# First attention with fp32 scores over 32-row tiles in four PSUM banks, normalisation on ScalarE, and a reordered expert mixture

## The diff under test

First attention: q and k are transposed in fp32 (4 transposes into one bank, no stacks of high and low halves). ScalarE copies k, and copies q twice with a scale of 1 or 0 for each row (even or odd heads), so that 32 rows hold two heads of which one is zeroed. Scores are 8 fp32 matmuls of 32 rows by 256 columns, in four row tiles that write four banks. The two normalisations of a tile move from VectorE to ScalarE (scale and bias per row; VectorE computes the bias). The attention's products with v are issued in two groups, each of two column tiles. GpSimd and ScalarE preparations for later blocks move from the last slots to slots 13 to 20, and their loads from ScalarE's queue to SyncE's.

Mixture: units go by expert and then half; 6 units are gathered ahead instead of 3, with 8 buffers; a unit's additions wait only for those of the expert before; the lists of the first four experts are taken before the second four are finished; Gelu's table is asked for early.

```diff
-                def scores(t, q, g):
-                    if g < 2:
-                        if later(t, 1):
-                            pe.wait_ge(sc_d, t * 4 + (g - 1))
-                    else:
-                        pe.wait_ge(sc_d, t * 4 + (g - 1))
-                    r = 64 * (g % 2)
-                    for j in range(4):
-                        h = head(g, j)
-                        last = pe.matmul(SC[g % 2][:, j * P:(j + 1) * P], kS[r:r + 64, q, h // 2, :],
-                                         qS[r:r + 64, q, h // 2, :], start=True, stop=True)
-                    last.then_inc(sc_p, 1)
...
+                        pe.wait_ge(pair_d, t + 1)
+                        if later(t, 1):
+                            pe.wait_ge(sc_d, t * ROWS)
+                        for c in range(C):
+                            for r in range(ROWS):
+                                last = pe.matmul(SC[r][:, c * 2 * P:(c + 1) * 2 * P], kT[32 * r:32 * r + 32, q, c, :],
+                                                 qP[32 * r:32 * r + 32, q, c, :, :].rearrange("p b t -> p (b t)"), start=True, stop=True)
+                                if c == C - 1:
+                                    last.then_inc(sc_p, 1)
...
-                def attend(t, q, g):
-
-                    pe.wait_ge(sc_d, t * 4 + (g + 1))
-                    for j in range(4):
-                        last = pe.matmul(O[32 * j:32 * j + 32, g * P:(g + 1) * P], v1[:, q, 4 * g + j, :],
-                                         sc[:, g, j, :], start=False, stop=True, skip_group_check=True)
+                def attend(t, q, rows_of):
+                    pe.wait_ge(sc_d, t * ROWS + (max(rows_of) + 1))
+                    for g in range(4):
+                        for r in rows_of:
+                            last = pe.matmul(O[32 * r:32 * r + 32, g * P:(g + 1) * P], v1[:, q, 4 * g + r, :],
+                                             sc[:, r, g, :], start=False, stop=True, skip_group_check=True)
                     return last
...
+                        for n in range(2 * C):
+                            last = pe.transpose(QK[:, n * P:(n + 1) * P], qk[:, q, n * P:(n + 1) * P], k.ident[:, :])
+                        last.then_inc(qkT_p, 1)
...
-                        for h in range(H // 2):
-                            last = pe.transpose(TK[:, :].bitcast(fp16)[:, h * P:(h + 1) * P],
-                                                stack[:, q, 1, 2 * h:2 * h + 2, :, :].rearrange("p h n d -> p (h n d)"), k.ident16[:, :])
-                        last.then_inc(kS_p, 1)
```

ScalarE, and the bias that VectorE computes for it:

```diff
+                        act.activation(xn[:, q, :], k.x[:, bass.ds(t, 1), :].squeeze(1), ACT.Identity, bias=drop[:, q, 0:1],
+                                       scale=rstd[:, q, 0:1]).then_inc(xn_d, 1)
...
+                        queries = QK[:, 0:D].rearrange("p (c t) -> p c t", c=C)
+                        for b in range(2):
+                            act.activation(qP[:, q, :, b, :], queries, ACT.Identity, bias=none[:, :], scale=parity[:, b:b + 1])
+                        act.activation(kT[:, q, :, :], QK[:, D:2 * D].rearrange("p (c t) -> p c t", c=C), ACT.Copy).then_inc(pair_d, 1)
+                        act.activation(qT[:, q, :, :], queries, ACT.Copy).then_inc(qT_d, 1)
...
-                        act.activation(kS[:, q, :, :], TK[:, :].bitcast(fp16).rearrange("p (h t) -> p h t", t=P), ACT.Copy).then_inc(kS_d, 1)
...
+                        dve.tensor_scalar(drop[:, q, 0:1], mv[:, q, 0:1], rstd[:, q, 0:1], -1.0, ALU.mult, ALU.mult).then_inc(drop_d, 1)
```

The mixture:

```diff
-    AHEAD_OF = 3
-    RING = 4
+    AHEAD_OF = 6
+    RING, YRING = 8, 4
+    BETWEEN = 20
...
         def unit(u):
-            return u // E, u % E
+            return u % HALVES, u // HALVES
...
                     pool.wait_ge(y_d, u + 1)
-                    if u >= 1:
-                        pool.wait_ge(scatter_s, u * PART * 16)
+                    if half == 0 and e > 0:
+                        for other in range(HALVES):
+                            pool.wait_ge(added[other], e * PART * 16)
...
+                act.activation(warm[:, :], k.eps[:, :], ACT.Gelu)
...
+                for c in range(SLOT_LO):
+                    low(0, c)
+                high(0)
+                for c in range(BETWEEN):
+                    low(1, c)
+                take(0)
+                for c in range(BETWEEN, SLOT_LO):
+                    low(1, c)
+                high(1)
+                take(1)
```

More of the change, by code:

```diff
@@ L264, in prepare_pool @@
                   channel_multiplier=1).then_inc(s.consts, 1)
+    block = k.block16[:, :].rearrange("p (e g) -> p e g", e=E)
+    before = k.before16[:, :].rearrange("p (e g) -> p e g", e=E)
+    if i == 14:
         pool.wait_ge(s.consts, 3)
-        block = k.block16[:, :].rearrange("p (e g) -> p e g", e=E)
-        before = k.before16[:, :].rearrange("p (e g) -> p e g", e=E)
         for m in (block, before):
@@ L281, in prepare_pool @@
                 pool.memset(k.units[:, n, m:m + 1], (m + 1) * 4.0 ** (1 - n)).then_inc(s.units, 1)
[L282 to L285, removed]
+    if i in (17, 18):
+        c = i - 17
         pool.wait_ge(s.w_hi, 2)
         for whole in (k.w, k.w_g):
-            for c in range(C):
-                pool.tensor_scalar(whole[:, c, :], whole[:, c, :], WS, None, ALU.mult).then_inc(s.w_whole, 1)
-    if i == 31:
+            pool.tensor_scalar(whole[:, c, :], whole[:, c, :], WS, None, ALU.mult).then_inc(s.w_whole, 1)
+    if i == 19:
         pool.wait_ge(s.w_whole, 2 * C)
@@ L313, in prepare_act @@
             act.activation(split[:, 0, :, :], whole[:, :, :], ACT.Copy, scale=WS).then_inc(s.w_hi, 1)
+    if i == 16:
         act.activation(k.b_part[:, 0, :], k.b_all[:, :], ACT.Copy).then_inc(s.b_hi, 1)
-    if i == 32:
+    if i == 18:
+        act.wait_ge(s.bias, 3)
+        act.wait_ge(s.b_hi, 1)
+        act.activation(k.bias[0:1, :], k.b_part[0:1, 0, :], ACT.Copy).then_inc(s.rows, 1)
+    if i == 29:
         act.wait_ge(s.b_rest, 1)
         act.activation(k.b_part[:, 1, :], k.b_rest[:, :], ACT.Copy).then_inc(s.b_hi, 1)
-        act.wait_ge(s.bias, 3)
+    if i == 30:
         act.wait_ge(s.b_hi, 2)
-        act.activation(k.bias[0:1, :], k.b_part[0:1, 0, :], ACT.Copy).then_inc(s.rows, 1)
         act.activation(k.bias[32:33, :], k.b_part[32:33, 1, :], ACT.Copy).then_inc(s.rows, 1)
+    if i == TILES:
         act.wait_ge(s.b_rest, 2)
@@ L359, in linear_attention @@
         qk = sb("qk", [P, 2, 2 * D])
-        stack = sb("stack", [P, 2, 2, H, 4, HD], fp16)
-        qS = sb("qS", [P, 2, H // 2, P], fp16)
-        kS = sb("kS", [P, 2, H // 2, P], fp16)
         qT = sb("qT", [P, 2, C, P])
-        sc = sb("sc", [P, 4, 4, P])
+        kT = sb("kT", [P, 2, C, P])
+        qP = sb("qP", [P, 2, C, 2, P])
+        sc = sb("sc", [P, ROWS, 4, P])
         outT = sb("outT", [P, 2, 4, P])
@@ new lines, in linear_attention @@
+        (w_loaded, wo_loaded, w_hi, w_lo, consts, cfill, dfill, x_first, x_next, x_loaded) = (sem(n) for n in (
+            "w_loaded", "wo_loaded", "w_hi", "w_lo", "consts", "cfill", "dfill", "x_first", "x_next", "x_loaded"))
+        (stats_d, mv_d, veps_d, rstd_d, drop_d, xn_d, xT_p, xT_d, xlo_d, qk_p, v_p, relu_d, v_d, feat_d, qkT_p, pair_d, qT_d,
+         sc_p, sc_d, st_p, kv_p, kvm_d, state_d, out_p, outT_d, o2_p, den_d, rden_d, o_d, oT_p, oT_d, olo_d, y_p,
+         x1_d, stats2_d, mv2_d, veps2_d, rstd2_d, drop2_d, xn2_d, x2T_p, x2T_d, x2lo_d, lg_p, lg_d, x1_s, xn2_s) = (
+            sem(n) for n in (
+                "stats_d", "mv_d", "veps_d", "rstd_d", "drop_d", "xn_d", "xT_p", "xT_d", "xlo_d", "qk_p", "v_p", "relu_d",
+                "v_d", "feat_d", "qkT_p", "pair_d", "qT_d", "sc_p", "sc_d", "st_p", "kv_p", "kvm_d", "state_d", "out_p",
+                "outT_d", "o2_p", "den_d", "rden_d", "o_d", "oT_p", "oT_d", "olo_d", "y_p", "x1_d", "stats2_d", "mv2_d",
+                "veps2_d", "rstd2_d", "drop2_d", "xn2_d", "x2T_p", "x2T_d", "x2lo_d", "lg_p", "lg_d", "x1_s", "xn2_s"))
@@ L405, in _ @@
                                  x_view[:, g * XCHUNK:(g + 1) * XCHUNK, :]).then_inc(x_loaded, 16)
+                prepare_loads(k, pre, sp, window, w1t, w2t)
                 def slot(i, p):
+                    t, q = i - 2, p
+                    if active(t):
+                        sp.wait_ge(xn2_d, t + 1)
+                        sp.dma_start(rows[bass.ds(t * P, P), 0:D], xn2[:, q, :]).then_inc(xn2_s, 16)
                     t, q = i - 1, (p + 1) % 2
@@ L411, in slot @@
                         sp.dma_start(x_base[bass.ds(t * P, P), :], x1[:, q, :]).then_inc(x1_s, 16)
[L412 to L414 removed]
+                looped(sp, slot, 1, LOOPS, TILES + 1, 4, 2)
                 sp.wait_ge(w_loaded, 48)
@@ L462, in _ @@
                 dve.memset(v1[:, :, :, HD:2 * HD], 1.0).then_inc(dfill, 1)
-                dve.memset(stack[:, :, :, :, 3, :].rearrange("p q n h d -> p (q n) h d"), 0.0).then_inc(dfill, 1)
```

(114 more changed lines are left out.)

308 lines of the change are left out of this document (108 added, 200 removed).

## What the kernel has to compute

```python
x = x + linear_attention(layernorm(x))       # causal, features elu+1, running state over tokens
x = x + mixture(layernorm(x))                # 8 experts, 256-256-256, at most 512 tokens each
x = x + windowed_attention(layernorm(x))
x = x + mixture(layernorm(x))

# linear attention
q = elu(x @ wq) + 1; k = elu(x @ wk) + 1; v = x @ wv
for each token: S += k^T v; z += k; out = (q S) / (q z + 1e-6)
y = out @ wo
# mixture
probs = softmax(x @ gate_w.T)
keep  = those tokens chosen by a 0.9 threshold, at most 512 per expert by rank
y     = sum over experts of score * (gelu(x @ w1[e].T) @ w2[e].T)
```

## Baseline

| | |
|---|---|
| median of 3 runs | 1127.64 us (1125.21 to 1128.99) |
| the profiled execution | 1126.15 us, span 1124.3 us |
| mean granted TensorE clock | 0.878 |
| busy: TensorE matmul, VectorE, ScalarE, GpSimd | 800.3, 683.8, 442.8, 437.8 us |
| HBM read, written | 33.98 MB, 28.05 MB |

### Its profile

How to read it: one execution, slowest core, us unless ns; L and a number is a source line. 1 busy time by engine, 2 the same in 40 slices (tenths; PEclk the granted TensorE clock), 3 DMA queues, 4 the chain that set the end, 5 groups by cost and what they waited for, 6 DMA issues and landing times. The chain is left out here.

```text
span 1124.3 us, 23492 instructions
## 1 busy us (share of the span) xinstructions
PE 800.3 (71%) x7463; PEld 547.0 (49%) x7494; DVE 683.8 (61%) x2570; ACT 442.8 (39%) x1069; POOL 437.8 (39%) x638
## 2 busy tenths in 40 slices
PE   3699999999999610376753899999999970047753
PEld 2466565656566400355641555555565550046642
DVE  4578878787877777811113777777777757771110
ACT  3345454555555210021113566666666640002110
POOL 2132111111111430167753555556555542026774
PEclk9989999999999855599886899999999995558998
DMA  5320000000000000034445122222222210013553
GB/s 187 127 96 30 20 28 19 28 23 23 23 23 24 25 14 0 15 70 79 81 61 180 59 64 67 72 70 77 71 74 72 72 49 9 0 30 62 81 84 49
DMA packets 63453, 62.93 MB, mean 56 GB/s; under 512 B 14483, under 2 KB 56854, under 8 KB 63382
## 3 DMA queue, kind: packets, MB, share of 16 engines
q1 hardware_dynamic: 45718, 39.61, 11.0%
q0 software_dynamic: 12288, 17.05, 9.3%
q10 hardware_dynamic: 5376, 5.40, 1.4%
HBM read 33.98 MB, written 28.05 MB: 55 GB/s over the span
## 5 line engine op out<-in xcount | busy, mean ns | idle before, releaser
L451 POOL TENSOR_TENSOR la_veps<-la_mv,eps 128x1 f32<-128x1 f32 x32 | 8.2, 256 | 272.0 <-DVE la_mv L584 272.0
L598 DVE TENSOR_TENSOR la_sc<-bank,la_causal 128x512 f32<-128x512 f32 x128 | 84.7, 682 | 6.4 <-PE bank L705 6.1
L206 PE MATMUL bank<-la_w,la_xT 128*128 128x256 f16 (+1 forms) x384 | 69.8, 332 | 6.6 <-DVE la_xT L518 6.6
L713 PE MATMUL bank<-la_sc,la_v 128*32 128x128 f32 x1024 | 56.1, 292 | 19.4 <-DVE la_sc L598 16.7
L1175 DVE TENSOR_SCALAR ma_y<-bank,ma_rows 128x256 f32<-128x256 f32 x32 | 14.0, 480 | 90.4 <-PE bank L1044 90.4
L1175 DVE TENSOR_SCALAR mb_y<-bank,mb_rows 128x256 f32<-128x256 f32 x32 | 14.0, 479 | 89.3 <-PE bank L1044 89.3
L1326 POOL TENSOR_TENSOR wa_vw<-wa_kw,wa_nw 128x640 f32<-128x640 f32 x32 | 40.9, 1277 | 63.2 <-DVE wa_nw L1439 63.2
L951 POOL DMA_INDIRECT out_dram<-mb_y,index x32 | 51.0, 1594 | 23.4 <-issue 9.1
L951 POOL DMA_INDIRECT middle<-ma_y,index x32 | 51.0, 1593 | 22.7 <-DVE ma_y L1175 10.9
L939 POOL DMA_INDIRECT ma_rows<-rows_a,index x32 | 32.1, 1004 | 67.5 <-DVE index L1166 58.7
L939 POOL DMA_INDIRECT mb_rows<-rows_b,index x32 | 31.9, 998 | 67.7 <-DVE index L1166 58.6
(11 more groups left out here) (363 smaller groups left out, 2507.2 us busy)
## 6 DMA issues: line engine op xcount, KB each, us to landing
wa_kw<-knear SPq DMA_DIRECT2D x32, 320.0 KB, 2.8
middle<-la_x SPq DMA_DIRECT2D x32, 128.0 KB, 1.7
rows_a<-la_xn SPq DMA_DIRECT2D x32, 128.0 KB, 1.7
out_dram<-wa_x SPq DMA_DIRECT2D x32, 128.0 KB, 2.1
rows_b<-wa_xn SPq DMA_DIRECT2D x32, 128.0 KB, 1.7
x_sb<-in_x_dram SPq DMA_DIRECT2D x7, 512.0 KB, 8.2
x_sb<-middle SPq DMA_DIRECT2D x7, 512.0 KB, 8.1
knear<-wa_qk SPq DMA_DIRECT2D x32, 80.0 KB, 1.6
```

The source lines that it names most:

```text
L206: last = pe.matmul(out, x[:, n, c, :], w[:, m, c, :], start=((n, m, c) == terms[0]), stop=((n, m, c) == terms[-1] and not after))
L598: dve.tensor_tensor(sc[:, g, :, :], SC[g % 2][:, :].rearrange("p (h t) -> p h t", t=P), causal[:, :].unsqueeze(1).broadcast_to([P, 4, P]), ...
L713: last = pe.matmul(O[32 * j:32 * j + 32, g * P:(g + 1) * P], v1[:, q, 4 * g + j, :], sc[:, g, j, :], start=False, stop=True, skip_group_ch ...
```

## Timing with the edit

The kernel now needs 0.64% less time.

The changed kernel takes 1120.32 us (median of 9 runs, 1115.3 to 1123.36); the kernel before takes 1127.64 us beside it. The ratio is 0.9936, 95% interval 0.992 to 0.9952: 7 us faster, where 30 were forecast. The profiled execution has a span of 1118.3 us and a mean granted clock of 0.877.

The account below looks back on a forecast made before the run. TensorE was taken to bind the first attention (busy 91.4 us of 100) and GpSimd the mixtures. Savings of 16 us over 32 tiles and 14 us in both mixtures gave 1098 us, range 1070 to 1128.

Parts of the forecast that it names:

- 16 us saved in the first attention: First attention: TensorE's lighter sum and fewer waits were to take 0.5 us off each of 32 tiles.
- 14 in the two mixtures: Mixtures: six more gathers in GpSimd's idle time save about 6 us, fewer waits 1 more; 7 us each.
- The failed step: First attention: VectorE loses some 1.7 us a tile, ScalarE a little, so most of TensorE's 0.9 us waits go.
- The term put at nothing: Moved preparations for later blocks: counted as zero, since they leave a tail but load the middle.
- the way described for the first attention: First attention: TensorE's sum about -0.2 us a tile plus most of 0.9 us of waits gone, -0.5 us a tile.
- TensorE's sum: First attention, per tile: -2.47 + 0.4 (transposes) + 1.7 (scores) + 0.2 (products with v), about -0.2 us.
- the 2.47 us removed: First attention, TensorE per tile: 16 fp16 stack transposes (1.24 us) and 16 fp16 score matmuls (1.23 us) taken off.
- The way to a slower kernel: First attention: fp32 row tiles don't overlap, scores 4.2 us, tile about 2.3 longer, kernel 1187 us; slower by over 0.3%: 0.11.
- The term that was mis-sized: Mixture: GpSimd's first addition won't come much earlier, since TensorE still makes the second list before the first unit.

## Looking back

### Why the prediction was wrong

The forecast was 1098 us, from 16 us saved in the first attention and 14 in the two mixtures. The time was 1120.3 us; the range of 1070 to 1128 held it, the size of the gain was missed by a factor of four. The first attention passes 32 tiles through a pipeline; tile times below are means over the 25 tiles of its middle, in the trace of each kernel.

**The main cause.** In the first attention a wait moved into the ring that sets the time of a tile. The normalisation went to ScalarE, which needs a bias per row, and VectorE computes that bias as one of the first instructions of its slot, ahead of all four masks. It must wait there for GpSimd's reciprocal root, which starts only after the last instruction of the slot before: 0.83 to 0.93 us a tile on VectorE. The masks, the masked state and TensorE behind them (it waits 1.5 us for the state) are all late by it. With the bias computed after the first mask, and nothing else changed, the kernel took 1097.4 us, a ratio of 0.9721 to the kernel before instead of 0.9936: 24 us. About 15 of them are 0.6 us a tile over the 25 tiles, and about 3.6 are three tiles in which TensorE's clock had fallen to 0.50 and now did not.

**The second cause.** The products with v were issued over two column tiles in turn instead of four. I put that at 0.2 us a tile; it cost about 0.45 (2.14 us at full clock against 1.70), and against the same two groups over four column tiles 0.84 (1.07 against 0.65 us each, twice). With all four column tiles in turn again, and the wait left as it was, the kernel took 1103.3 us (0.9782), 17 us less, although TensorE stood idle for 16% of the time. Of the 0.84 us the tile gave 0.52, as ScalarE's copies then ended last. With both mended it took 1082.1 us (0.9589).

**The failed step.** It is the sentence that, as VectorE loses 1.7 us a tile and ScalarE a little, most of TensorE's 0.9 us of waits should go as well, from which I took 0.5 us off a tile. VectorE lost less than that, 1.2 us (8.95 to 7.74 busy a tile), and a lighter engine isn't an earlier one: its order put a wait of 0.9 us at the head. TensorE's idle time went from 8.6 to 16.2 us of 100. A tile took 11.85 us after 11.11, 0.75 more instead of 0.5 less. With the wait mended it took 11.08, as in the kernel before; only with the order of the products mended too did it take 10.61, the 0.5 less that was forecast.

**The term put at nothing.** The preparations for later blocks, moved away from the last tiles, and their loads, moved to SyncE's queue, were counted as zero. The 25 tiles alone made the first attention 18.6 us longer, yet it ended only 5.6 us later, because the tiles at its two ends, where the loads and the preparations had stood, became 14.4 us shorter (1.4 us are lost ahead of the first tile). A few of the preparations still stand in the last tiles. At the start a tile of 19.70 us is gone, in which ScalarE's queue had issued eight loads while VectorE waited 7.93 us; that part is 8.8 us. At the end, where a tile of 14.74 us had held a normalisation of 3.70 us on VectorE beside GpSimd's preparations (0.41 elsewhere), it is 5.6 us. The kernel before with the mixture alone changed, and so with the preparations in their old places, still has both (19.85 and 14.75 us). No run moved the preparations by themselves, and the end also gains or loses by the other changes, so 14.4 us is the difference of two traces and not their tested worth.

**Where luck came in.** The time fell in the range, and on the side called likely, through this uncounted gain and the mixtures, and not by the way described for the first attention. In the same way the 1097.4 us of the run with the bias moved are close to the forecast of 1098 by chance: its tiles are no faster than those of the kernel before.

**What was right in kind.** TensorE's sum: I forecast -0.2 us a tile. By the groups the four row tiles of fp32 scores took 1.15 us for eight products, not 1.7; four transposes of q and k took 0.66, that is 0.25 more than the two of before; with the 2.47 us removed and the 0.45 of the products with v this is -0.6. TensorE's busy time fell by 0.34 us a tile (10.16 to 9.82), and by 0.5 with the bias moved, where the clock did not fall. The way to a slower kernel, row tiles that don't overlap in fp32, did not happen: one after another the eight were put at 4.2 us. The Trainium skill's page TensorEngine Tiling (Array Packing), under Overview, gives up to four times for a contraction of 32 rows or less; 4.2, an estimate from the rows of before, against the measured 1.15 is 3.7 times, and so far the trace agrees.

**The mixtures.** The forecast was 7 us each, 6 of them from GpSimd's idle time ahead of its first addition. The traces show 5.7 and 5.9, and the kernel before with the mixture alone changed took 1118.5 us (0.9909), 10.3 us less. Behind the first addition the stage gained more than forecast, 9.4 us in the first mixture and 8.1 in the second, with the rows of six units gathered ahead instead of three. The term that was mis-sized is the start of the first addition, which I put at about the same time: it starts 3.7 us later in the first mixture and 2.1 in the second. VectorE's timeline in the first mixture shows why, after the change:

```profile
473.93 2.99 DVE L1143 TENSOR_SCALAR index<-bank 32x4 int32<-32x4 f32 x16 [2.17 <-PE bank L983]
476.94 1.35 DVE L1129 TENSOR_SCALAR ma_is_lo<-ma_lo 128x128 f16<-128x128 f16 x12
478.21 3.42 DVE L1134 SCALAR_TENSOR_TENSOR ma_hi_token<-ma_hi,token 128x128 f16<-128x128 f16 x16
485.86 2.98 DVE L1143 TENSOR_SCALAR index<-bank 32x4 int32<-32x4 f32 x16 [4.22 <-PE bank L983]
```

Taking the first four lists early costs VectorE a wait of 2.17 us and 2.99 us of copies before it can go on with the other four. These two make up 5.2 of the 5.4 us by which TensorE begins the second list later. TensorE makes the second list before it turns the first unit, so the first unit starts later (78.2 us after the stage's begin, 74.7 before) though its rows were gathered sooner. No run took the lists in the old order with six units ahead, so how much that would give is open.

**Slots of a loop.** They take 0.40 us longer than those written out, 11.82 against 11.42, where before a looped slot took 11.06 and one written out 11.14 to 11.16; 0.4 us over some 16 tiles is an estimated 6 us. The same 0.39 to 0.43 us stands in every variant of the changed attention, so it is not the bias or the column order. About 0.16 of it is a longer gap on VectorE between the statistics of the coming tile (L523) and the third mask (an idle time of 0.19 us there in looped slots, none in those written out); the rest is spread over gaps of 0.05 to 0.1 us. What makes them stays open.

### What to carry to other kernels

When work moves from one engine to another, look at what small instruction the new place needs, where in an engine's fixed order it stands, and what it waits for: one instruction of 0.21 us on 128 values cost 24 us here because it stood ahead of four masks. Do not read a stage by its two ends alone: the first attention ended 5.6 us later, and in it 18.6 us of slower tiles were nearly hidden by 14.4 us at its ends. An engine at 84% busy is not the limit by its share, but an edit of its order can still give 17 us; find the ring of instructions from one tile to the same instruction of the next, add it up, and cut what lies in it. In issuing fp32 products of 32 output columns, go round all four column tiles.

### What the runs showed of the hardware

- Eight fp32 products of 32 output columns (16 instructions) took 1.07 us when they alternated over two column tiles and 0.65 us when they went round four, in the same place of the kernel.
- Eight fp32 products of 32 rows by 256 columns over four row tiles into four banks took 1.15 us together, where each instruction alone shows 0.40 us.
- ScalarE's normalisation of 128x256 with scale and bias per row took 0.60 us, reading SBUF. From one bank of PSUM, a copy of q with scale and bias per row took 0.56 us and a plain copy of k 0.38. The Trainium skill's page ScalarE: Activation LUTs, under What ACT_TABLE_LOAD costs, puts each operand of one value per row at about 93 ns; two of them are 0.19 us, the difference here is 0.18, so the trace agrees.
- Where the granted clock was 0.50, a group of eight products over two column tiles took 1.92 us instead of 1.07 (the changed kernel, at 120.47 us).
- Eight loads issued in a row from ScalarE's queue took it 8.5 us (43.38 to 51.91), one of them 5.06 us; its next activation began at 52.01. TensorE was idle for 7.25 us beside them; its granted clock fell in that time and was 0.50 from 52 to 62 us.
- A GpSimd power of one column took 0.55 us at the end of a slot and 1.03 us in the mean in the middle of it, beside a busy VectorE. It was off the ring there; the reason was not looked for.
